# Two-layer decoder on one core: other steps for the context sums and squares, constant products between turn and heads

**Profiler page.** How to read it: one execution, slowest core, us unless ns; L and a number is a source line. 1 busy time by engine, 2 the same in 40 slices (tenths; PEclk the granted TensorE clock), 3 DMA queues, 4 the chain that set the end, 5 groups by cost and what they waited for, 6 DMA issues and landing times.

```text
span 867.7 us, 10553 instructions
## 1 busy us (share of the span) xinstructions
PE 797.6 (92%) x3703; PEld 571.8 (66%) x3703; DVE 610.9 (70%) x884; ACT 545.7 (63%) x1011; POOL 246.0 (28%) x151
## 2 busy tenths in 40 slices
PE   4786999999999899987999989999999999999984
PEld 2454655655565465653877766778888788787763
DVE  1946899999999996456776666657677675772266
ACT  1442778777787665046777744767777676766562
POOL 4250000000000001000000010667677676677460
PEclk9989899999999999998999988999999999999996
DMA  5625444454463311242000010101021020000000
GB/s 129 142 64 129 97 108 117 92 139 113 100 142 81 80 34 33 85 170 54 0 1 1 0 28 1 30 1 49 1 49 38 13 49 2 22 22 1 22 1 11
DMA packets 48278, 48.80 MB, mean 56 GB/s; under 512 B 32248, under 2 KB 41888, under 8 KB 48225
## 3 DMA queue, kind: packets, MB, share of 16 engines
q1 hardware_dynamic: 42961, 45.54, 21.4%
q10 hardware_dynamic: 5265, 2.60, 1.3%
HBM read 28.50 MB, written 0.34 MB: 33 GB/s over the span
## 4 chain that ended last, share of the span: by engine, by line
PE 72%; DVE 18%; ACT 5%; issue 3%; DMA 1%; POOL 1%; ACTq 0%; SPq 0%; POOLq 0%; DVEq 0%
PE ps L933 13%; PE ps L767 12%; PE ps L867 5%; PE ps L1218 4%; PE ps L916 4%; PE ps L917 4%; PE ps L918 4%; PE ps L731 4%; PE ps L753 3%; DVE MX L1826 3%; PE ps L955 3%; PE ps L654 3%; DVE prob_room L1868 2%; PE ps L719 2%; DVE MXC L1799 1%
## 5 line engine op out<-in xcount | busy, mean ns | idle before, releaser
L644 POOL TENSOR_TENSOR PL<-P,PH 125x896 fp32r<-125x896 f32 x96 | 208.4, 2172 | 122.4 <-ACT PH L1510 122.4
L767 PE MATMUL ps<-prob_room,CX 125*97 125x448 f32 (+1 forms) x384 | 176.4, 542 | 0.0
L1507 ACT ACTIVATE P<-ps,col_top 125x896 f32<-125x896 f32 x96 | 97.0, 1010 | 79.7 <-PE ps L918 79.2
L1365 ACT ACTIVATE prob_room<-ps,col_top 125x448 f32<-125x448 f32 x192 | 120.2, 629 | 23.3 <-PE ps L753 23.1
L1799 DVE TENSOR_REDUCE MXC<-ps 128x2 f32<-128x1000 f32 (+1 forms) x77 | 88.4, 1148 | 61.3 <-PE ps L867 61.3
L1868 DVE SCALAR_TENSOR_TENSOR prob_room<-prob_room 125x448 f32<-125x448 f32 x192 | 113.7, 619 | 22.2 <-ACT prob_room L1365 18.0
L753 PE MATMUL ps<-QS,KS 98*125 98x224 f32 x384 | 117.6, 388 | 0.7 <-ACT prob_room L1365 0.7
L1826 DVE TENSOR_REDUCE MX<-ps 112x1 f32<-112x1500 f32 x64 | 109.2, 1710 | 12.3 <-PE ps L731 12.2
L753 PEld LDWEIGHTS ps<-QS,KS 98*125 98x125 f32 x384 | 70.8, 189 | 56.9 <-issue 47.2
L1510 ACT ACTIVATE PH<-ps,col_top 125x896 fp32r<-125x896 f32 x96 | 96.1, 1001 | 0.0
L632 POOL MEMSET CTH<- 1x1500 f32 x2 | 2.6, 1343 | 269.9 <-PE ps L753 269.9
(11 more groups left out here) (382 smaller groups left out, 1467.8 us busy)
## 6 DMA issues: line engine op xcount, KB each, us to landing
KS<-KH SPq DMA_DIRECT2D x64, 187.5 KB, 3.9
RB<-scratch SPq DMA_DIRECT2D x14, 448.0 KB, 3.9
KS<-KL SPq DMA_DIRECT2D x32, 187.5 KB, 3.9
raw<-in_ctx_dram SPq DMA_DIRECT2D x8, 562.5 KB
CX<-in_ctx_dram SPq DMA_DIRECT2D x7, 562.5 KB
prob_room<-scratch SPq DMA_DIRECT2D x16, 224.0 KB, 3.1
wide_room<-in_L_attn_Whg_dram SPq DMA_DIRECT2D x4, 768.0 KB, 7.9
prob_room<-in_L_attn_Wo_dram SPq DMA_DIRECT2D x4, 384.0 KB, 8.8
```

Source lines behind the costliest of these rows:

```text
L644: pool.tensor_tensor(PL[g % 3][:, :, :], P1[g % 2][:, :, :], PH[g % 3][:, :, :].bitcast(F32), ALU.subtract).then_inc(on("p_split"), 1)
L767: mm(bank(6 + half, n)[0:CA, :], CX0[b % 4][:, kt, :], P[:, i % PB, 0:n], start=(kt == 0), stop=(kt == KT - 1)).then_inc(on("p_used"), 1)
L1365: fn(P[:, i % PB, 0:HALF], bank(3 + i % SB, HALF)[0:KP, :], ACT.Exp, bias=col_top[0:KP, 0:1]).then_inc(on("p_made"), 1)
L1507: fn(P1[g % 2][:, :, :], src, ACT.Exp, bias=col_top[0:KP, 0:1])
```

**Timings so far.**

| what | value |
|---|---|
| time, median of 3 runs | 871.39 us |
| the profiled execution, its time and span | 869.39 us, 867.7 us |
| TensorE busy | 797.6 us, 92% |
| VectorE busy | 610.9 us, 70% |
| ScalarE busy | 545.7 us, 63% |
| chain that ended last, by engine | PE 72%, DVE 18%, ACT 5%, issue 3% |
| mean granted clock of TensorE | 0.973 |

**Computes.**

```python
x = x + L0_attn(ln(x));  x = x + L0_xattn(ln(x), ctx);  x = x + L0_ffn(ln(x))   # 16 heads of 8, ffn quantized
x = x + L1_attn(ln(x));  x = x + L1_xattn(ln(x), ctx);  x = x + L1_ffn(ln(x))   # gated recurrence; 16 heads of 64

def L1_xattn(x, context, g_x, b_x, g_c, b_c, Wq, Wk, Wv, Wo):
    xn = layer_norm(x, g_x, b_x)
    cn = layer_norm(context, g_c, b_c)          # mean and variance of each context row
    q, k, v = heads(xn @ Wq), heads(cn @ Wk), heads(cn @ Wv)
    attn = softmax(q @ k.T / sqrt(64))
    return merge(attn @ v) @ Wo
```

**Patch.** The sums of the eight contexts get (batch, step) places of their own, at steps 7 and 13 in place of steps 0 and 7. The squares start at step 8 of batch 0 and take 15 steps of each batch instead of 14. In the feed-forward, five constant products become seven. Ahead of the second loop the turn moves between the two products of the norm, and three constant products follow the second of these.

```diff
-C_SQUARE = (0, 1, 2, 3, 6, 8, 10, 12, 13, 15, 17, 18, 20, 23)
+C_SUM = {(0, 7): 0, (0, 13): 1, (1, 7): 2, (2, 7): 3, (3, 7): 4, (3, 13): 5, (4, 7): 6, (5, 7): 7}
+C_SQUARE = [(b, i) for b in range(B) for i in (0, 1, 2, 3, 6, 8, 10, 12, 13, 15, 16, 17, 18, 20, 23) if b or i > 7][0:KT * B]
...
-            stream(5, 1)
+            stream(7, 1)
             peak(3)
...
             turn(0, 0, 4)
             turn(0, 1, 6)
-            norm(4, X[:, :])
+            pe.wait_ge(on("ln_in"), 5)
+            mm(bank(0, N), center[:, :], X[:, :], start=True, stop=True).then_inc(on("ln_centred"), 1)
             turn(1, 0, 2)
+            pe.wait_ge(on("ln_squared"), 5)
+            mm(bank(1, N), mean128[:, :], SQ[:, 0, :], start=True, stop=True).then_inc(on("ln_var"), 1)
+            stream(3, 7)
             pe.wait_ge(on("yx_ready"), 1)
             pe.wait_ge(on("vo_copied"), 2)
             heads_first(T1[:, :])
...
-                        if i in C_SQUARE:
-                            k = len(C_SQUARE) * b + C_SQUARE.index(i)
-                            if k < KT * B:
-                                c_square(k // KT, k % KT)
+                        if (b, i) in C_SQUARE:
+                            k = C_SQUARE.index((b, i))
+                            c_square(k // KT, k % KT)
...
-                        if i == 0 and b + 1 < B:
-                            c_sum(b + 1 if b else 0)
-                        if i == 7 and b == 0:
-                            c_sum(1)
+                        if (b, i) in C_SUM:
+                            c_sum(C_SUM[b, i])
```

**Predicted.** TensorE was taken to bound both loops, so its lost time counts in full. First loop -5, feed-forward -0.4 and ahead of the second loop -4 sum to -9.4 us, so 862 us, range 855.5 to 868.5.

**Outcome.** Run time went down by 1.3%.

The kernel after takes 860.67 us, the median of 4 runs (859.88 to 861.19); the kernel before, in the runs beside it, 872.5 us (870.54 to 873.94). The ratio is 0.9865 with a 95% interval of 0.9841 to 0.9889. The profiled execution took 860.67 us with a span of 858.9 us; its mean granted clock is 0.982, against 0.973 before.

What follows compares the result with a forecast made beforehand.

Steps and rivals of the forecast that it cites:

- The start of the first loop: First loop's first step: TensorE stands still until the first clip, about 3 us less idle time; held clock counted as 1 us.
- The later waits: First loop, at 292 us: the wait of 3.13 us goes too; TensorE idled less than that, worth 1.5 us.
- The sums at step 7: First loop: sums at step 7 meet the row maxima on VectorE and may return 0.5 us.
- The feed-forward: Two more constant products shorten the idle time before 393 us; the 0.57 clock there is mostly off the path: -0.4 us.
- Ahead of the second loop: Turn and three constant products fill idle time before the heads; if the clock holds (3 in 4), some 5 us, counted -4.
- The strongest way to the other side: Sums at step 7 delay each batch's clips about 1 us, clock falls anyway before the heads: some 873 us; no own chance.

**Why the prediction was right.**

The forecast was 862 us, faster, from two sums: 5 us in the first loop and 4 us ahead of the second. The kernel took 860.67 us against 872.5. Both mechanisms are shown: the waits for the sums in the loop, and the clock ahead of the second loop. The sizes of several terms were off, one had the wrong sign, and that the start of the loop came out near its forecast is partly luck. The stages that the change touches became 12.6 us shorter, against 9.4 us forecast.

- **The main cause is two gains of about equal size.** In the first loop ScalarE no longer stands behind sums of the context that VectorE has not made: 6.7 us. Ahead of the second loop three constant products keep TensorE's clock from falling: 5.9 us. With the loop's part alone the kernel took 863.0 us against 872.94, with the products' part alone 866.52 us, and in each trace, from the first exponential to the end of the second loop, only the stages of that part were shorter, by 6.9 and 6.0 us. One of the four runs with the loop's part alone took 858.87 us, with a span of 857.1 us; the shortest stages of all traces, with the slow clock ahead of the second loop, add up to 859.7. It left no trace, so whether the clock sometimes holds without the products stays open.
- **The start of the first loop: forecast about 4 us, measured 3.2.** ScalarE waited 4.26 us for the first context sum, and copies that TensorE needed stood behind this wait. The Trainium skill, "TensorE: Matmul & The Clock Gate" (the section "Architectural detail"), states that the queues of ScalarE and VectorE are strictly in order; the trace agrees: copies whose data lay ready were issued only after the 4.26 us. With that wait alone put back, the first batch took 40.29 us, as before (40.22), instead of 37.03, and the clock fell to 0.50 again. The forecast took 3 us of idle time of TensorE and 1 us for the clock, half of the 2 us that it allowed at most, since VectorE was "nearly as busy"; but VectorE was busy for only 2.42 of those 4 us. Measured over the batch it is the other way round: TensorE's idle time fell by 1.3 us (5.64 to 4.37), and the same 145 products took 1.9 us less (34.58 to 32.66) at a clock of 1.00 in place of 0.92. The two errors nearly cancel.
- **The start wins more at first than it keeps.** Measured from the first exponential, the fourth starts 5.85 us earlier than before (4.11 us after it instead of 9.96), and the first of the second batch only 3.19. In between, in the kernel after, ScalarE waits 2.81 us for a transfer of the next batch's keys, a wait that the kernel before does not have, and the lead over the kernel before falls from 5.76 to 3.91 us across it; VectorE is busy for 30.32 of the 34 us from the first clip on, and across a wait of 3.40 us for it, at 111.07 us, the lead falls from 4.28 to 2.99 us. That the transfers and VectorE take the rest back is read from these waits and was not tried by itself.
- **The later waits: forecast 1.5 us, measured 2.5.** The largest of them, 3.13 us for the eighth context's sum, stands at the start of the seventh batch. The first twelve steps of that batch took 16.91 us before (288.53 to 305.44) and 14.43 after (285.00 to 299.43). By the end of that batch 2.2 us of it are left. The forecast put the price at less than the wait, since TensorE idled less. Over the 28 us around the wait TensorE was idle for 2.69 us before and 0.80 after (25.31 and 27.20 us busy), which is 1.9 us of the gain; where the rest comes from was not traced.
- **The sums at step 7: forecast a loss of 0.5 us, measured a gain of 1.26** from the second batch to the seventh (120.83 to 288.53 against 118.56 to 285.00). One more wait for a sum lies in that stretch, of 0.97 us in the sixth batch, and that batch became 0.45 us shorter; of the others three became 0.3 to 0.5 us shorter and one 0.4 us longer. So the feared loss at step 7 did not come; what gives the gain beyond the one wait was not tried. With only the first wait put back it was 0.97 us.
- **The feed-forward: forecast 0.4 us, measured nothing** (38.51 and 38.56 us; the unchanged kernel alone took 38.51 and 38.24 in two profiles). The gain came and went: TensorE's product for the last maximum of the quantization starts 32.36 us into the stage instead of 32.79 (361.25 to 393.61, 367.00 to 399.79). But the clock falls all the same, later, and the feed-forward's second product behind it, which lies on the path, takes 3.35 us instead of 2.72. In the two traces of kernels with the same products but the first wait of the loop still there, the stage took 40.05 us, 1.5 us more.
- **Ahead of the second loop: forecast 5 us if the clock holds, at 3 in 4; measured 5.9, and in all four traces of kernels with the three products the clock is 1.00 there.** Without them the clock fell to 0.50 in the heads, the stretch took 128.40 us as before (128.43) and the kernel 864.51 us. With them, and the turn back in its old place, it took 122.49 us and the kernel 859.23 us. The forecast counted the turn's move among the things that fill the idle time; it is worth nothing. It put the three products at 1.2 us; they take 2.10. VectorE's row maxima then bound the end of the stretch, as forecast: VectorE is busy for 7.80 of its last 8 us. The Trainium skill, "TensorE: Matmul & The Clock Gate" (Part 1, on the clock gate), states that the slow clock is the default and activity releases it; the traces agree in part: with 0.66 us of idle time or none ahead of the heads the clock stayed at 1.00, with 1.74 or 2.59 us it fell to 0.50, but once fallen, in the kernel before, it stayed there for 13 us although the profile has TensorE busy all that time.
- **The strongest way to the other side** was that sums at step 7 hold up the clips and the clock falls anyway, for 873 us. Neither came.
- **Why the profiles show 8.8 us and the medians 11.8.** The first profile of the kernel before is one of its fastest executions (869.39 us, clock 0.973). A second one, 873.84 us at 0.967, ran every stage to the end of the second loop within 1 us of the first, and its tail 3.7 us longer with more of it at the low clock; the kernel after's tail is 2.9 us longer in the same way. How far the medians move with such tails was seen in these two traces only.

**What to carry to other kernels.**

Where an engine works in order, a wait for a side product holds all that stands behind it: set the side product's consumer to a step that its producer has surely passed, and look for it at the start of a loop, where the producer itself waits for a transfer. Constant products pay where they keep the clock up for a stretch in which TensorE's own work is on the path (2.1 us of them for 5.9 us here); where the clock falls all the same, they only move the slow stretch, and it may land on the path. Compare stages between the same two instructions, and profile the old kernel twice, before a difference in the tail is put down to the change.

**What the runs showed of the hardware that was not expected.**

- The clock fell without a long standstill: in the kernel before the longest idle times of TensorE in the 10 us ahead of the fall at 513 us were 1.02, 0.81 and 1.74 us, and 13 us at 0.50 followed (513 to 526 us), though the profile has TensorE busy for all of them (window of the kernel before, columns as above):

```profile
513.00:526.00 13.00, 13.00 (x61) 11.58 (x61) 5.89 (x7) 3.96 (x6) 0.00 (x0) 0.50 0.03 8
```

Products of constants of 2.10 us ahead of the heads, and the shorter idle time that they leave, changed that in four traces of four.
- The same instructions take the low clock in one execution and not in the next: the tail of the unchanged kernel took 32.45 us in one profile and 36.17 in another. The Trainium skill, "TensorE: Matmul & The Clock Gate" (Part 1, on the clock gate), states that the slow stretch at a kernel's start varies from run to run. The two traces agree: up to the first exponential they took 80.61 us at a mean clock of 0.958 and 81.59 us at 0.937.
- With two more products of constants the feed-forward of 38.5 us was 1.5 us longer in the two kernels in which the first loop had not been shortened at its start, and no longer in the three in which it had. Why was not tried.
